# Moving loads and stores from the sync queue to GpSimd, and a bias addition to another stage

## What was changed

GpSimd's queue takes over the loads of `WfT`, and the loads and stores of the `x` tiles in both feed-forwards. SyncE keeps the transposes, the stores of the ternary weight, the `xs` blocks and the last tile's store. The sixteen accumulations of `bo` move from the first feed-forward into the loop that loads the projections' weights, one in every second round. In the output projection SyncE loads block n+3 after storing block n (before: n+4), so it waits for the store of block n-1.

```diff
+def load_x(eng, M, S, f, j):          # body as before, issued by eng
+def store_x(eng, M, S, f, j):         # body as before, issued by eng
...
 def sync_program(sp, M, S):
-    load_x(0, 0)
-    load_x(0, 1)
-    load_x(0, 2)
     sp.dma_start(out=M.vecs[:, 0:NVEC], in_=M.vec).then_inc(S.vec_in, 16)
     for j in range(3):
         turn_xq(0, j)
-    sp.wait_ge(S.wf_in[KD - 1], 16)
-    load_x(0, 3)
-    load_x(0, 4)
...
     for j in range(NTL):
-        store_x(0, j)
         if 2 <= j < NTL - 2:
             turn_xq(0, j + 2)
         turn_zn(j)
-        if j + NX < NTL:
-            load_x(0, j + NX)
...
-        if n in (41, 43, 45):
-            sp.wait_ge(S.wo_mm, 40)
-            load_x(1, (n - 41) // 2)
         if n in (48, 52):
             turn_xq(1, (n - 48) // 4)
-        if n + 4 < 64:
-            load_xs(n + 4)
+        if 1 <= n < 61:
+            load_xs(n + 3)
     sp.wait_ge(S.wo_mm, 64)
-    load_x(1, 3)
-    turn_xq(1, 2)
-    load_x(1, 4)
-    turn_xq(1, 3)
-    for j in range(NTL - 1):
-        store_x(1, j)
-        if 2 <= j < NTL - 2:
-            turn_xq(1, j + 2)
-        if j + NX < NTL:
-            load_x(1, j + NX)
+    for j in range(2, NTL):
+        turn_xq(1, j)
...
 def gpsimd_program(po, M, S):
+    load_x(po, M, S, 0, 0)
+    load_x(po, M, S, 0, 1)
+    for c in range(KD):
+        po.dma_start(out=M.wf[c][:], in_=M.WfT[rows(c), :]).then_inc(S.wf_in[c], 16)
+        if c == 3:
+            load_x(po, M, S, 0, 2)
+    load_x(po, M, S, 0, 3)
+    load_x(po, M, S, 0, 4)
     wait_wq(po, S, KD - 1)
     load_wp(0)
-    for j in range(14):
-        add_bo(j)
+    for j in range(NTL):
+        store_x(po, M, S, 0, j)
+        if j + NX < NTL:
+            load_x(po, M, S, 0, j + NX)
     po.wait_ge(S.xq_turned, 16 * NTL)
-    po.wait_ge(S.mm_pair, 30)
     for b in (1, 2, 3):
         load_wp(b)
-    for j in (14, 15):
-        add_bo(j)
     for b in range(4, 40):
         po.wait_ge(S.pr_mm, proj_done(b - 4))
         load_wp(b)
+        if 5 <= b < 37 and b % 2:
+            add_bo((b - 5) // 2)
...
     po.wait_ge(S.wo_mm, 40)
+    for j in range(3):
+        load_x(po, M, S, 1, j)
     for c in range(9, 12):
         load_wr(c)
     po.wait_ge(S.wo_mm, 64)
+    load_x(po, M, S, 1, 3)
+    load_x(po, M, S, 1, 4)
     for c in range(12, KD):
         load_wr(c)
+    for j in range(NTL - 1):
+        store_x(po, M, S, 1, j)
+        if j + NX < NTL:
+            load_x(po, M, S, 1, j + NX)
...
 def scalar_program(a, M, S):
-    for c in range(KD):
-        a.dma_start(out=M.wf[c][:], in_=M.WfT[rows(c), :]).then_inc(S.wf_in[c], 16)
```

More of the change, by code:

```diff
@@ L156, in allocate @@
     S.x_st = (sems("xa_st", NX), sems("xb_st", NX))
+    S.last_st = sem("last_st")
     S.bn_done = sem("bn_done")
@@ L229, in wait_wq @@
         eng.wait_ge(S.wqd, c + 1 - sum(d < c for d in MADE))
-def sync_program(sp, M, S):
[L233 to L246, removed]
+def load_x(eng, M, S, f, j):
+    src = M.xN if f == 0 else M.s_x2
+    if j >= NX:
+        eng.wait_ge(S.x_st[f][j % NX], 16 * (j // NX))
+        if f == 0:
+            eng.wait_ge(S.zn_done, j - NX + 1)
+    if f == 1:
+        wait_x2(eng, S, j)
+    eng.dma_start(out=M.x[f][j % NX][:], in_=src[rows(j), :]).then_inc(S.x_in[f][j % NX], 16)
+def store_x(eng, M, S, f, j):
+    dst = M.s_x1 if f == 0 else M.OUT
+    eng.wait_ge(S.ev_pair, 32 * f + 2 * j + 2)
+    eng.dma_start(out=dst[rows(j), :], in_=M.x[f][j % NX][:]).then_inc(S.x_st[f][j % NX], 16)
+def sync_program(sp, M, S):
     def turn_xq(f, j):
@@ L313, in sync_program @@
                      in_=M.xs[n % 4][:]).then_inc(S.xs_st[n % 4], 16)
-        if n in (41, 43, 45):
-            sp.wait_ge(S.wo_mm, 40)
-            load_x(1, (n - 41) // 2)
         if n in (48, 52):
             turn_xq(1, (n - 48) // 4)
-        if n + 4 < 64:
-            load_xs(n + 4)
+        if 1 <= n < 61:
+            load_xs(n + 3)
     sp.wait_ge(S.wo_mm, 64)
-    load_x(1, 3)
-    turn_xq(1, 2)
-    load_x(1, 4)
-    turn_xq(1, 3)
-    for j in range(NTL - 1):
-        store_x(1, j)
-        if 2 <= j < NTL - 2:
-            turn_xq(1, j + 2)
-        if j + NX < NTL:
-            load_x(1, j + NX)
+    for j in range(2, NTL):
+        turn_xq(1, j)
     for k, (a, b) in enumerate(((0, 1024), (1024, 1536), (1536, 2048))):
         sp.wait_ge(S.ev_pair, 63 + k)
-        sp.dma_start(out=M.OUT[rows(15), a:b], in_=M.x[1][0][:, a:b]).then_inc(S.x_st[1][0], 16)
+        sp.dma_start(out=M.OUT[rows(15), a:b], in_=M.x[1][0][:, a:b]).then_inc(S.last_st, 16)
+    sp.wait_ge(S.last_st, 48)
     for i in range(NX):
-        sp.wait_ge(S.x_st[1][i], 96 if i == 0 else 48)
+        sp.wait_ge(S.x_st[1][i], 48)
     sp.wait_ge(S.wq_st, 16 * KD)
```

## The computation

```python
# per core: x is (2048, 2048); H = 2560
def ffn(x, weight):                      # weight (2048, 2048)
    alpha = max(mean(abs(weight)), EPS)
    w_q = clip(round(weight / alpha), -1, 1)
    beta = max(max(abs(x), axis=-1) / 127, EPS)
    x_q = clip(round(x / beta), -127, 127)
    return (x_q @ w_q.T) * alpha * beta
x = x + 0.5 * ffn(layernorm(x), W)
z = layernorm(x)
left  = gelu(z @ Wl + bl)
u     = conv4(z @ Wr + br) + conv_b
r, i  = sigmoid(u @ Wa + ba), sigmoid(u @ Wi + bi)
a     = exp(-8 * softplus(-lam) * r)
h_t   = a_t * h_(t-1) + sqrt(1 - a_t**2) * (i * u)_t
x = x + (left * h) @ Wo + bo
x = x + 0.5 * ffn(layernorm(x), W)       # same W
```

## Where the time went without the edit

| | |
|---|---|
| Time, median of 3 runs (lowest to highest) | 2255.3 us (2242.32 to 2418.76) |
| Profiled execution, its own time | 2238.57 us |
| Its span (slowest core; all cores) | 2236.7 us (2212.8 to 2236.7) |
| TensorE busy | 1994.7 us (89%) |
| VectorE / ScalarE / GpSimd busy | 801.8 / 730.3 / 56.9 us |
| DMA, mean over the span | 256.37 MB, 115 GB/s |
| Chain that ended last | TensorE 67%, DMA 21%, SyncE's queue 5%, VectorE 3% |

### One profiled run, no edit

How to read it: one execution, slowest core, us unless ns; L and a number is a source line. 1 busy time by engine, 2 the same in 40 slices (tenths; PEclk the granted TensorE clock), 3 DMA queues, 4 the chain that set the end, 5 groups by cost and what they waited for, 6 DMA issues and landing times.

```text
span 2236.7 us, 22672 instructions; the slowest of 8 cores (2212.8 to 2236.7 us)
## 1 busy us (share of the span) xinstructions
PE 1994.7 (89%) x9090; PEld 891.8 (40%) x9090; DVE 801.8 (36%) x854; ACT 730.3 (33%) x640; POOL 56.9 (3%) x101
## 2 busy tenths in 40 slices
PE   0276779799999999999999999999996999839999
PEld 0132334344444444444444444444442344314444
DVE  3764543255552000023334333433330111325664
ACT  2563454233332111135444544444420000102331
POOL 0000000000000000000000000000000000000000
PEclk9998999899999999999999999999998999969999
DMA  9689999722223633221312313223148444556663
GB/s 308 193 218 205 222 221 206 140 38 38 38 38 57 122 76 76 57 62 43 66 40 60 66 34 66 52 48 66 36 88 196 142 122 133 173 163 175 193 193 115
DMA packets 152359, 256.37 MB, mean 115 GB/s; under 512 B 105664, under 2 KB 105792, under 8 KB 136896
## 3 DMA queue, kind: packets, MB, share of 16 engines
q1 hardware_dynamic: 135984, 155.31, 24.4%
q0 software_dynamic: 13968, 82.84, 21.4%
q10 hardware_dynamic: 2304, 16.78, 2.2%
HBM read 218.21 MB, written 85.98 MB: 136 GB/s over the span
## 4 chain that ended last, share of the span: by engine, by line
PE 67%; DMA 21%; SPq 5%; DVE 3%; ACTq 1%; issue 1%; ACT 1%; DVEq 0%
PE pp L477 31%; PE pp L459 24%; DMA s_x<-xs 13%; PE pp L404 12%; DMA xqT<-xq 5%; SPq L253 3%; DMA znT<-zn 2%; ACTq L574 1%; DMA xs<-s_x 1%; SPq L302 1%; DMA s_x<-x 1%; DVE wf L792 1%; SPq L258 1%; DVE xq L716 0%; DVE sm L702 0%
## 5 line engine op out<-in xcount | busy, mean ns | idle before, releaser
L477 PE MATMUL pp<-u,wgt 128*128 128x512 bf16 x3200 | 690.8, 379 | 0.0
L459 PE MATMUL pp<-znT,wp 128*128 128x512 bf16 x2560 | 554.8, 380 | 12.2 <-DMA znT<-zn 12.2
L477 PEld LDWEIGHTS pp<-u,wgt 128*128 128x128 bf16 x3200 | 313.1, 98 | 377.6
L459 PEld LDWEIGHTS pp<-znT,wp 128*128 128x128 bf16 x2560 | 250.9, 98 | 316.0 <-issue 15.3
L404 PE MATMUL pp<-wq,xqT 128*128 128x512 bf16 x1024 | 238.9, 396 | 66.8 <-DMA xqT<-xq 57.9
L404 PE MATMUL pp<-wr,xqqT 128*128 128x512 bf16 x1024 | 224.5, 382 | 33.5 <-DVE xs L854 32.9
L404 PEld LDWEIGHTS pp<-wq,xqT 128*128 128x128 bf16 x1024 | 102.5, 101 | 202.8 <-issue 95.1
L838 DVE TENSOR_SCALAR ge<-ge 128x1024 f32<-128x1024 f32 x40 | 27.8, 694 | 403.6 <-ACT ge L659 403.6
L487 PE MATMUL pp<-wo,gatB 128*128 128x512 bf16 x640 | 144.7, 386 | 29.7 <-DVE xs L854 29.6
L404 PEld LDWEIGHTS pp<-wr,xqqT 128*128 128x128 bf16 x1024 | 100.1, 98 | 158.0 <-issue 39.4
L487 PE MATMUL pp<-wo,gatA 128*128 128x512 bf16 x640 | 141.0, 382 | 5.9 <-DVE xs L854 5.8
(11 more groups left out here) (80 smaller groups left out, 1167.4 us busy)
## 6 DMA issues: line engine op xcount, KB each, us to landing
wgt<-WG POOLq DMA_DIRECT2D x20, 1280.0 KB, 9.0
wp<-WP POOLq DMA_DIRECT2D x40, 512.0 KB, 6.1
wf<-WfT ACTq DMA_DIRECT2D x16, 1024.0 KB, 33.9
x<-xN SPq DMA_DIRECT2D x16, 1024.0 KB, 13.7
s_x<-x SPq DMA_DIRECT2D x16, 1024.0 KB, 16.3
s_x<-vbo POOLq DMA_DIRECT2D x16, 1024.0 KB, 14.4
xs<-s_x SPq DMA_DIRECT2D x64, 256.0 KB, 3.6
s_x<-xs SPq DMA_DIRECT2D x64, 256.0 KB, 4.0
```

The costliest lines, as they stand in the source:

```text
L459: mm = pe.matmul(M.pp[n % 4][:, q * 512:(q + 1) * 512], M.wp[b % 4][:, i * 128:(i + 1) * 128], M.znT[:, o:o + 512], start=(i == 0), stop=( ...
L477: mm = pe.matmul(M.pp[m % 4][:, q * 512:(q + 1) * 512], M.wgt[b % 2][:, k:k + 128], M.u[c][:, o:o + 512], start=(c == 0), stop=(c == KH - 1))
```

## On the chip

The edit saved 5.5% of the run time.

The changed kernel took 2126.08 us (median; lowest 2121.97). Its ratio to the kernel before is 0.9448, with a 95% interval of 0.9375 to 0.9521. Some executions of both kernels were disturbed (2258.86 us after, up to 2469.87 us before), so the ratio is taken from undisturbed ones. The profiled execution took 2128.16 us with a span of 2126.6 us; TensorE is busy 1980.2 us (93%).

What follows compares the result with a forecast made beforehand. It took DMA work and queue waits, not TensorE, to bound the first feed-forward, start and output projection; 46 + 15 + 5 + 35 = 101 us off 2255.3, predicting 2152 us, range 2100 to 2205.

Steps and rivals of the forecast that it cites:

- The DMA engines are what the first feed-forward waits for, and without the bias a tile needs 14 to 15 us of them: First feed-forward: TensorE isn't the limit; moving the bias additions away should leave near 14 to 15 us per tile.
- On a queue of their own the transposes land in 5.6 us, so two fit in 11 to 15 us: First feed-forward, sync queue: transposes no longer behind loads and stores land in 5.6 us, two in 11 to 15 us.
- 15.3 us a tile gain 46 us: First feed-forward: at 15.3 us a tile, fourteen tiles gain 46 us, most of what TensorE waits for there.
- The clock, forecast back at full: First feed-forward, fourteen tiles: the clock returns to full as the 46 us are gained.
- Tiles ahead of the weight in one queue bring the mean 15 us earlier: Start: first tiles ahead of the weight are quantised earlier, taking 15 us from TensorE's 90.0 us wait for the mean.
- 5 us at the last transposes: End of the first feed-forward: the last transposes before the projections gain 5 us.
- 35 us in the output projection: Output projection: waiting for an older store removes all of the 32.9 us wait, almost nothing of the 35.5 us before it.
- Two transposes of 8 to 9 us each keep a tile at 18 us, the way to no gain: First feed-forward: transposes stay slow beside GpSimd's traffic and the weight comes 20 us later, leaving 2240 us; within 2%: 0.09.

## Review

### Why the prediction was right in direction and place, and wrong in two causes and two sizes

The change made the kernel 5.5% faster (ratio 0.9448). The main cause is two parts of it, each shown alone. Moving the sixteen bias additions out of the first feed-forward is worth 77.4 us of the start of the gates (958.7 to 881.3 us, mean over the cores; the kernel with only that change took 2158.71 us, ratio 0.9652). Waiting for an older store in the output projection is worth 48.7 us there (376.4 to 327.7 us with only that change). The part that gives the change its name, loads and stores on GpSimd's queue with the transposes alone on the sync queue, costs 18.6 us at the start of the gates: with the bias moved, the gates begin at 881.3 us with every queue as before, at 887.0 us with the weight and the first five tiles on GpSimd's queue, and at 899.9 us with all tiles of the first feed-forward on it.

The prediction's sum was 101 us: 46 us from the first feed-forward's tiles, 15 us from the weight's mean, 5 us from the last transposes, 35 us from the output projection. (Taken off 2255.3 us it leaves 2154, not the 2152 us predicted.) The slowest cores' spans fell by 110.1 us, from 2236.7 to 2126.6 us. Two steps failed by their cause: that the first tiles ahead of the weight bring the mean earlier by 15 us (it came 3.9 us later), and that a queue of their own makes two transposes fit in 11 to 15 us (it made them slower than one queue for all). Two terms failed by their size: the output projection gave 60.3 us instead of 35, the largest miss, and the last transposes 10.0 instead of 5. The misses partly cancel, which is luck.

- **The DMA engines are what the first feed-forward waits for, and without the bias a tile needs 14 to 15 us of them: right, the figure a little high.** These are the windows from 200 to 300 us of the kernel before, of the one with the bias move alone, and of the changed one (TensorE's busy us and matmuls first; clock, DMA share and GB/s last):

```profile
200.00:300.00 100.00, 79.88 (x341) 34.29 (x340) 49.18 (x85) 48.42 (x53) 4.06 (x5) 0.93 1.05 216
200.00:300.00 100.00, 99.74 (x463) 45.06 (x462) 69.49 (x115) 68.39 (x74) 0.00 (x0) 1.00 1.00 215
200.00:300.00 100.00, 94.93 (x428) 42.24 (x426) 62.25 (x103) 59.41 (x62) 9.64 (x12) 0.97 0.93 199
```

  The kernel before had a DMA share of 1.05 with 341 matmuls, or 5.33 tiles: 19.7 us of all engines per tile. With the bias move alone it was 1.00 with 463 matmuls, 7.23 tiles: 13.8 us, and TensorE, which needs as much for a tile, is full. A bias addition thus took about 6 us of the sixteen engines. A second reading agrees: in the projections, which ran on without a gap in TensorE, the additions raised the DMA share from 0.31 of 532 us to 0.51 of 518 us, or 6.2 us each.
- **On a queue of their own the transposes land in 5.6 us, so two fit in 11 to 15 us: wrong.** That time was read in the second feed-forward, whose transposes stood between loads and stores on one queue. Alone on the sync queue, beside GpSimd's loads and stores, they took 10.1 and 8.0 us (median); with the tiles back on the sync queue 8.8 and 4.7 us. The DMA work hardly changed with the queue: over the fourteen tiles, on the mean of the cores, it is 13.0 us of all engines per tile with the bias move alone and 13.2 us in the changed kernel. The Trainium skill says in "DMA: Bandwidth & Descriptors", section "Issuing engines are not separate DMA queues", that transfers run on the same 16 engines whichever engine starts them; the 13.0 and 13.2 us agree.
- **15.3 us a tile gain 46 us: the sum was near, its reason only in part right.** The fourteen tiles gained 43.0 us on the slowest cores (16.0 us a tile) and 57.4 us on the mean (15.0 us a tile). The bias move alone brings them to 201.9 us, 14.4 us a tile; the queue, which was to help, gives back 22.8 us of that on the slowest cores and 8.1 us on the mean. With the bias still in the stage, the same queue change made the tiles slower than before: 281.8 us against 267.7 us. The clock, forecast back at full, rose from 0.91 to 0.95 over these tiles.
- **Tiles ahead of the weight in one queue bring the mean 15 us earlier: wrong, it came 3.9 us later.** VectorE must see the first tile turned before it quantises the second into the one buffer `xq`, and only then sums the rest of the weight; after the change it stood idle there for 38.3 us. The first tile was quantised earlier, and its transpose began at 23.8 instead of 45.3 us, but then took 47.8 instead of 22.2 us while the weight came in. It landed 0.2 us after the last load ahead of it (71.6 and 71.4 us), as before 1.1 us after (67.4 and 66.3 us); that last load was the weight's before and is the fifth tile's now, since GpSimd issues the fourth and fifth tile right behind the weight. The weight's last row itself was not later (65.5 against 66.3 us). With the rest of the weight held back until that transpose had landed, it took 5.4 us and the mean was ready at 87.3 us; the next transpose then took 38.4 us. In these traces the mean hangs on when the loads in front of a transpose are through, not on when it is issued; that the two tiles' loads make the 3.9 us is read from the landings, and no run left them out.
- **5 us at the last transposes: 10.0 us (6.8 us on the mean of the cores).** The wait for `znT` at the start of the projections fell from 12.2 to 0.6 us; 3.4 us came in its place, for the `wp` weight that now stands behind the last tile's store.
- **35 us in the output projection, the 32.9 us wait whole and next to nothing of the 35.5 us before it: the mechanism was right, the size was not.** It was 60.3 us on the slowest cores and 51.5 us on their mean. The 35.5 us fell to 15.5 us, because the many short waits in the middle of the stage had the same cause as the long one behind it: the sync queue stood 259.9 us behind stores to land with the old order put back into the changed kernel, and 66.0 us with the new one. Only the first two or three waits stayed (15.5 us after, 18.3 us in the kernel with this part alone), while the stage's weights come in beside the first blocks; that these two collide was not tried. The waits make 52.9 us of the 60.3; in the other 7 us the matmuls ran faster. Around the long wait TensorE was busy 54.8 of 90 us at a granted clock of 0.81 of full speed, in the same place after the change it was nearly always busy at 1.00:

```profile
1950.00:2040.00 90.00, 54.82 (x239) 23.02 (x238) 28.82 (x41) 11.18 (x9) 2.74 (x4) 0.81 0.50 144
1901.00:1930.00 29.00, 28.38 (x133) 12.73 (x131) 9.59 (x14) 4.53 (x4) 3.15 (x6) 1.00 0.58 178
```

- **Two transposes of 8 to 9 us each keep a tile at 18 us, the way to no gain: the times came about, the tile did not.** 10.1 and 8.0 us add up to 18.1 us, but a tile took 16.0 us: time to landing includes standing behind another transfer, and the two overlap (one pair was under way from 172.6 to 192.3 us and from 180.5 to 194.0 us). Such medians can't be added to a period.

What stays open is why the tiles cost more on GpSimd's queue. Of the 12.9 us from 887.0 to 899.9 us, 8 are in the fourteen tiles and 5 in the projections, where TensorE waits for `wp` behind the last tile's store. In the tiles, GpSimd's order makes a load wait until the store before it has landed (90.7 us of waits, seven times), and the transposes share the engines with another queue; these runs don't part the two, and no run tried a third engine's queue.

### What to carry to other kernels

Where a stretch shows a DMA share of 1 and another stage leaves the engines idle, move work out of the stretch first: sixteen additions moved were worth 77 us, and giving the same transfers to another issuing engine cost 19 us here. Before adding up landing times, work out the engines' time per unit (share times period) and compare it with the period of the engine to be fed. Don't issue a small transfer that others wait for into a bulk of large ones, nor more loads behind that bulk: a transpose landed only when they had. In a ring of buffers, let the queue wait for an older transfer than the one it has just issued: one block of distance was worth 49 us over 64 blocks.

### What was not expected of the hardware

A transpose of 512 KB that took 5.4 us beside little other traffic took 22.2 to 47.8 us while the 16 MB weight came in, and landed 0.2 to 1.4 us after the last of the large loads issued before it, on every core of every kernel here. An accumulating addition of a broadcast row to 1 MB cost about 6 us of all sixteen engines, and taking it out halved the landing of the transposes beside it: from 17.5 to 8.7 us for `xq` and from 8.7 to 4.6 us for `zn`.
